# Three products of u and delta per sample move from GpSimd to VectorE, and two weighings move back

**Profiler page.** One profiled execution on the slowest core, in us unless ns is written; L12 is line 12 of the kernel. 1 busy time (PEld: TensorE's weight loads), 2 busy tenths in 40 slices (PEclk: granted clock), 3 DMA queues, 4 the chain that ended last, 5 costly groups with the idle time before them and its releaser, 6 DMA issues. The chain is left out here.

```text
span 5853.7 us, 54902 instructions
## 1 busy us (share of the span) xinstructions
PE 5084.6 (87%) x11424; PEld 2072.0 (35%) x11424; DVE 5131.9 (88%) x4064; ACT 3321.3 (57%) x3938; POOL 5402.2 (92%) x2340
## 2 busy tenths in 40 slices
PE   5889988888988888898988888888888889888788
PEld 2333333333333333333333333333333333333232
DVE  4899989889998989899998899999888999988794
ACT  3566556656565556656555665655565665555340
POOL 4999999999999999999999999999999999999600
PEclk8999999999999999999999999999999999998996
DMA  4544444455354444544444454444445444454316
GB/s 111 125 121 101 122 122 127 101 122 131 94 127 119 123 107 114 136 101 120 114 123 115 106 136 108 114 117 123 121 103 129 119 102 121 122 127 101 96 39 175
DMA packets 289693, 678.66 MB, mean 116 GB/s; under 512 B 126836, under 2 KB 127380, under 8 KB 287092
## 3 DMA queue, kind: packets, MB, share of 16 engines
q1 hardware_dynamic: 285876, 666.67, 45.6%
q10 hardware_dynamic: 3520, 9.44, 0.5%
HBM read 575.66 MB, written 48.23 MB: 107 GB/s over the span
## 5 line engine op out<-in xcount | busy, mean ns | idle before, releaser
L783 POOL TENSOR_TENSOR state<-du,bt 128x1024 f32<-128x1024 f32 x1536 | 3593.5, 2369 | 28.6 <-PE ypsum L505 28.6
L505 PE MATMUL ypsum<-state,ident 128*128 128x512 f32 x6144 | 3004.8, 629 | 298.1 <-POOL state L793 206.0
L738 ACT ACTIVATE decay<-delta,aneg 128x1024 f32<-128x1024 f32 x1536 | 1694.1, 1109 | 1030.0 <-DVE state L971 793.8
L965 DVE TENSOR_TENSOR_SCAN decay<-decay,state 128x1024 f32<-128x1024 f32 x832 | 1900.0, 2284 | 172.5 <-ACT decay L738 151.4
L505 PEld LDWEIGHTS ypsum<-state,ident 128*128 128x128 f32 x6144 | 1208.3, 202 | 1866.5 <-issue 1515.6
L793 POOL TENSOR_TENSOR state<-state,ct 128x1024 f32<-128x1024 f32 x704 | 1667.6, 2369 | 1.6 <-DVE state L965 1.6
L965 DVE TENSOR_TENSOR_SCAN state<-decay,state 128x1024 f32<-128x1024 f32 x704 | 1605.7, 2281 | 70.8 <-ACT decay L738 70.6
L971 DVE TENSOR_TENSOR state<-decay,ct 128x1024 f32<-128x1024 f32 x832 | 1017.2, 1223 | 136.8 <-DMA ct<-bc_d 70.7
L390 PE MATMUL mm<-xpad,r 96*96 96x512 f32 x1152 | 529.7, 596 | 1.6 <-DVE xr L863 0.9
L500 PE MATMUL ypsum<-yn,ident 128*128 128x512 f32 x384 | 263.4, 823 | 212.3 <-ACT yn L677 209.8
L390 PE MATMUL mm<-yn,selj 128*96 128x512 f32 x768 | 341.6, 594 | 8.1 <-DMA dft<-in_dft 7.2
(11 more groups left out here) (189 smaller groups left out, 3232.2 us busy)
## 6 DMA issues: line engine op xcount, KB each, us to landing
bt<-bc_d SPq DMA_DIRECT2D x2048, 128.0 KB, 3.0
ct<-bc_d SPq DMA_DIRECT2D x2048, 128.0 KB, 4.1
du<-r SPq DMA_DIRECT2D x192, 128.0 KB, 2.3
bc_d<-r SPq DMA_DIRECT2D x64, 256.0 KB, 3.0
xin<-in_x SPq DMA_DIRECT2D x33, 384.0 KB, 3.8
du<-xrev SPq DMA_DIRECT2D x96, 128.0 KB, 2.3
du<-xwrap SPq DMA_DIRECT2D x96, 128.0 KB, 2.4
x3d<-x SPq DMA_DIRECT2D x32, 384.0 KB, 3.5
```

What stands on the lines that cost most here:

```text
L505: last = nc.tensor.matmul(ypsum[:, HALF * h:HALF * (h + 1)], ident[:, :], state[u % STATE_RING][:, HALF * h:HALF * (h + 1)], start=(m == 0 ...
L738: nc.scalar.activation(decay[u % DECAY_RING][:, :], delta[:, j, :], ACT.Exp, scale=aneg[:, j, n:n + 1]).then_inc(exp_done, 1)
L783: nc.gpsimd.tensor_tensor(state[u % STATE_RING][:, :], du[:, j, :], bt[m][:, :], ALU.mult).then_inc(dbu_done, 1)
L965: V.tensor_tensor_scan(h if pool_weighs(u) else d, d, h, 0.0, ALU.mult, ALU.add).then_inc(scan_done, 1)
```

**Starting point.**

| | before |
|---|---|
| time of the profiled execution | 5855.58 us |
| its span | 5853.7 us |
| GpSimd (POOL) busy | 5402.2 us, 92% |
| VectorE (DVE) busy | 5131.9 us, 88% |
| TensorE (PE) busy | 5084.6 us, 87% |
| ScalarE (ACT) busy | 3321.3 us, 57% |
| GpSimd busy from 2000 to 3000 us | 992.94 us |
| VectorE busy from 2000 to 3000 us | 906.66 us |

**Task.**

```python
delta = jax.nn.softplus(dts + dt_projs_bias[None, :, :, None])
...
def step(h, inp):
    d, u, Bt, Ct = inp
    dA = jnp.exp(d[..., None] * A)
    h = dA * h + (d * u)[..., None] * Bt[:, :, None, :]
    y = jnp.einsum('bkdn,bkn->bkd', h, Ct)
    return (h, y)
```

**Patch.** The three products per sample are made by VectorE, in slots 82, 94 and 10, after the softplus sums of the same block in slots 78, 90 and 5. GpSimd no longer makes them, and weighs all 24 odd units, 11 and 35 among them, where VectorE weighed those two before.

```diff
-PRE_V = gn_v(1) + [...] + gn_v(2) + ["s1", "b1", "dl0", "dl1"]
+PRE_V = gn_v(1) + [...] + gn_v(2) + ["s1", "b1", "dl0", "du0", "dl1", "du1"]
-PRE_G = ["du0", "du1"]
-LATE_V = ["dl2"]
+LATE_V = ["dl2", "du2"]
-LATE_G = ["du2"]
...
-AT = {... 'pool': {'du2': 22, 'du0': 80, 'du1': 92}, 'dve': {... 'dl2': 5, 'dl0': 78, 'dl1': 90}}
+AT = {... 'dve': {... 'dl2': 5, 'dl0': 78, 'dl1': 90, 'du0': 82, 'du1': 94, 'du2': 10}}
...
 def pool_weighs(u):
-    return u % 2 == 1 and u not in (11, 35)
+    return u % 2 == 1
...
                 if half == 0 and m == 0:
-                    wait_step(pool, preg if j < 2 else lateg, b, f"du{j}")
+                    wait_step(pool, prev if j < 2 else latev, b, f"du{j}")
...
-            def times_delta(steps, vsteps, b, j):
-                wait_step(pool, vsteps, b, f"dl{j}")
-                wait(pool, u_in[j], b * 64 + 64)
-                nc.gpsimd.tensor_tensor(du[:, j, :], du[:, j, :], delta[:, j, :], ALU.mult).then_inc(steps.sem, 1)
...
+            def times_delta(steps, b, j):
+
+                wait_step(dve, steps, b, f"dl{j}")
+                wait(dve, u_in[j], b * 64 + 64)
+                V.tensor_tensor(du[:, j, :], du[:, j, :], delta[:, j, :], ALU.mult).then_inc(steps.sem, 1)
...
                     if s == at[f"dl{j}"]:
                         sum_softplus(prev, prea, b, j)
+                    if s == at[f"du{j}"]:
+                        times_delta(prev, b, j)
...
                 if s == AT["dve"]["dl2"]:
                     sum_softplus(latev, latea, b, 2)
+                if s == AT["dve"]["du2"]:
+                    times_delta(latev, b, 2)
```

More of the change, by code:

```diff
@@ L65 @@
 SOFT = ("ab", "ee", "el")
-PRE_V = gn_v(1) + ["pa", "po", "r1", "rr", "cv0", "cv1"] + gn_v(2) + ["s1", "b1", "dl0", "dl1"]
+PRE_V = gn_v(1) + ["pa", "po", "r1", "rr", "cv0", "cv1"] + gn_v(2) + ["s1", "b1", "dl0", "du0", "dl1", "du1"]
 PRE_A = (["su1"] + gn_a(1) + ["xp", "er", "wl", "w0", "w1"] + gn_a(2) + ["xs0", "xs1", "xs2", "xf0", "xf1", "xs3",
          "xt0", "xt1", "xd"] + [f"{s}{j}" for j in range(2) for s in SOFT])
-PRE_G = ["du0", "du1"]
 PRE_P = ["ga1", "gb1", "r", "w0", "w1", "cv0", "cv1", "ga2", "gb2", "xf0", "xf1", "xt0", "xt1",
          "dt00", "dt01", "dt10", "dt11"]
-LATE_V = ["dl2"]
+LATE_V = ["dl2", "du2"]
 LATE_A = [f"{s}2" for s in SOFT]
-LATE_G = ["du2"]
 LATE_P = ["dt20", "dt21"]
@@ L81 @@
 SLOTS = 2 * UNITS
-AT = {'sync': {'in': 46, 'x3': 56, 'x1': 49, 'u0': 65, 'bc': 74, 'u1': 78, 'u2': 81, 'dt': 71}, 'pe': {'dt20': 0, 'dt21': 1, 'ga1': 4, 'gb1': 8, 'cb0': 9, 'cb1': 11, 'r': 14, 'ga3': 20, 'w0': 19, 'gb3': 22, 'w1': 23, 'cv0': 33, 'l0': 39, 'l1': 43, 'cv1': 48, 'ga4': 49, 'gb4': 51, 'ga2': 54, 'gb2': 55, 'c0': 54, 'c1': 55, 'xf0': 61, 'xf1': 64, 'xt0': 67, 'xt1': 68, 'dt00': 71, 'dt01': 73, 'dt10': 80, 'dt11': 84}, 'act': {'sp20': 3, 'sp21': 4, 'rt1': 8, 'xp': 11, 'er': 14, 'wl': 19, 'w0': 24, 'rt3': 28, 'xw': 33, 'mz0': 34, 'w1': 28, 'mz1': 36, 'ge': 45, 'rt4': 51, 'x4': 54, 'c0': 55, 'rt2': 58, 'c1': 58, 'xs0': 60, 'xs1': 61, 'xs2': 63, 'xf0': 64, 'xf1': 65, 'xs3': 66, 'xt0': 69, 'xt1': 70, 'xd': 73, 'sp00': 79, 'sp01': 81, 'sp10': 88, 'sp11': 90, 'z2': 0, 'z0': 77, 'z1': 82, 'su1': 2, 'sq1': 4, 'sq2': 56, 'sq3': 20, 'sq4': 49}, 'pool': {'du2': 22, 'du0': 80, 'du1': 92}, 'dve': {'nm1': 8, 'cb0': 12, 'cb1': 17, 'wl': 18, 'nm3': 29, 'm0': 36, 'm1': 39, 'cv0': 40, 'x3': 46, 'cv1': 55, 'nm4': 53, 'nm2': 60, 'dl2': 5, 'dl0': 78, 'dl1': 90}}
+AT = {'sync': {'in': 46, 'x3': 56, 'x1': 49, 'u0': 65, 'bc': 74, 'u1': 78, 'u2': 81, 'dt': 71}, 'pe': {'dt20': 0, 'dt21': 1, 'ga1': 4, 'gb1': 8, 'cb0': 9, 'cb1': 11, 'r': 14, 'ga3': 20, 'w0': 19, 'gb3': 22, 'w1': 23, 'cv0': 33, 'l0': 39, 'l1': 43, 'cv1': 48, 'ga4': 49, 'gb4': 51, 'ga2': 54, 'gb2': 55, 'c0': 54, 'c1': 55, 'xf0': 61, 'xf1': 64, 'xt0': 67, 'xt1': 68, 'dt00': 71, 'dt01': 73, 'dt10': 80, 'dt11': 84}, 'act': {'sp20': 3, 'sp21': 4, 'rt1': 8, 'xp': 11, 'er': 14, 'wl': 19, 'w0': 24, 'rt3': 28, 'xw': 33, 'mz0': 34, 'w1': 28, 'mz1': 36, 'ge': 45, 'rt4': 51, 'x4': 54, 'c0': 55, 'rt2': 58, 'c1': 58, 'xs0': 60, 'xs1': 61, 'xs2': 63, 'xf0': 64, 'xf1': 65, 'xs3': 66, 'xt0': 69, 'xt1': 70, 'xd': 73, 'sp00': 79, 'sp01': 81, 'sp10': 88, 'sp11': 90, 'z2': 0, 'z0': 77, 'z1': 82, 'su1': 2, 'sq1': 4, 'sq2': 56, 'sq3': 20, 'sq4': 49}, 'dve': {'nm1': 8, 'cb0': 12, 'cb1': 17, 'wl': 18, 'nm3': 29, 'm0': 36, 'm1': 39, 'cv0': 40, 'x3': 46, 'cv1': 55, 'nm4': 53, 'nm2': 60, 'dl2': 5, 'dl0': 78, 'dl1': 90, 'du0': 82, 'du1': 94, 'du2': 10}}
 MIX_PIECES, CONV_PIECES = 3, 5
@@ L192, in layers_0_to_2 @@
         sum_done, y_out = sem("sum_done"), sem("y_out")
[L193 to L196, removed]
+        prev, prea, prep = (Steps(sem(f"pre_{n}"), s) for n, s in (("dve", PRE_V), ("act", PRE_A), ("pe", PRE_P)))
+        latev, latea, latep = (Steps(sem(f"late_{n}"), s) for n, s in (("dve", LATE_V), ("act", LATE_A), ("pe", LATE_P)))
         pov, poa, pop = (Steps(sem(f"post_{n}"), s) for n, s in
@@ L818, in body @@
                         weigh(i - 1, 1 - p, u - WEIGH_LAG + UNITS)
[L819 to L825, removed]
             for u in range(INPUT_LEAD):
```

**Estimate beforehand.** GpSimd was taken to bound the kernel throughout: 74 us saved against 108 us given back, net +34 us, 5887 us, less a few microseconds hidden in the GpSimd instruction's start, gave 5883 us, range 5772 to 5908.

**Outcome.** Run time went up by 4.1%.

The changed kernel takes 6091.77 us (median of four runs, 6091.29 to 6093.13) against 5851.49 us for the kernel before (median of four as well): 1.0409 times as long, with a 95% interval of 1.0391 to 1.0427. The span of the profiled execution grew from 5853.7 to 6089.5 us, by 235.8 us, 7.4 us for each of the 32 samples.

A forecast was written before the change was run, and what follows sets the result against it.

The forecast's parts named there:

- GpSimd sets the time, and one instruction less per sample gives back 74 us: GpSimd's slots per sample fall from 73 to 72; at 2.31 us over 32 samples, 74 us off the time.
- Three more VectorE passes against two fewer cost nothing by themselves: On VectorE, busy 88% of the span: one more pass of about 1.1 us per sample, by itself costing nothing.
- VectorE and GpSimd get in each other's way with such a pair: The product reads u and delta from SBUF beside GpSimd instructions also reading two SBUF operands; contention was taken as likelier.
- the likelier side: The changed kernel being slower than the one before, given a chance of 0.52.
- They take turns, so that GpSimd stands for each product, 96 x 1.13 = 108 us: At each VectorE product GpSimd stands still 1.13 us: 108 us given back against 74 us gained, net +34 us.
- The one cost that the forecast counted: GpSimd standing still during VectorE's 96 products, 1.13 us each, 108 us in all.
- The strongest way to the other side, products beside GpSimd at no cost, 5779 us,: VectorE's products run without holding up GpSimd, so the 74 us stay gained: 5779 us; chance of faster 0.38.
- The slow end of the range, 5908 us: Upper limit of the time predicted for the whole changed kernel, in a range from 5772 to 5908 us.

**Why the prediction was wrong.**

The kernel became 240 us slower because the product of u and delta, with both operands in SBUF, held up VectorE while GpSimd ran, and with it the scans that GpSimd needed next. With only this product's second operand moved, from a PSUM tile (whose values are not the right ones) to delta in SBUF, the kernel went from 5820.2 to 6131.6 us, by 311 us. A sample has three blocks, and so three such products; weighings are GpSimd's instructions that multiply a scan's result by `ct`.

- **GpSimd sets the time, and one instruction less per sample gives back 74 us: this held.** With the products on VectorE reading PSUM the kernel took 5820 us, 27 us under the 5848 us measured for the old kernel beside it. The saved 74 us are in it; waits for late scans, 37 us more than before, and for TensorE, 15 us more, took most of the gain back.
- **Three more VectorE passes against two fewer cost nothing by themselves: not quite.** In that same run GpSimd waited 39 us before its weighings, where the old kernel had 1.6 us. VectorE's slack over the span did not help where a sample begins; why it is late there was not tried.
- **VectorE and GpSimd get in each other's way with such a pair: this held,** and it made slower the likelier side.
- **They take turns, so that GpSimd stands for each product, 96 x 1.13 = 108 us: this step failed.** GpSimd's own standing was less than that: its instructions became longer by 64 us in all. What was left out is the other engine's wait. VectorE did not get its turn after one GpSimd instruction. For the first block's product it stood through four of them, 10.6 us with the product itself, until GpSimd had nothing released; and GpSimd had run out because the scan it needed lay behind the waiting product. GpSimd then stood 6.9 us in each of 31 samples, 213.8 us in all.
- **That the direction was right is in part luck.** The 64 us by which GpSimd's instructions grew are less than the 74 us saved. The one cost that the forecast counted, at its measured size, would have left the kernel about as fast as before; the waits for held-up scans, which it did not count, made it slower.
- **What sets the size of that loss** was shown by moving it. With this product directly ahead of the scan that GpSimd needs, the wait was 3.4 us and the time 5983 us, 108 us less. With a wait added to GpSimd, so that it pauses just where the product begins, the wait was 1.3 us, and the loss over the old kernel fell from 4.1% to 1.9%, though part of it moved to the third block's products.
- **The strongest way to the other side, products beside GpSimd at no cost, 5779 us,** did not happen: only the 1.2 us products that read PSUM came near it. The slow end of the range, 5908 us, had no term for a queue of scans held up behind a product.

**What to carry to other kernels.**

Before work is moved between VectorE and GpSimd, look where each operand lies: here a pass that reads PSUM ran beside a busy GpSimd in 1.2 us, and the same pass with both operands in SBUF took 4.5 us in the mean. When an engine can be held up, price what stands behind it in its queue, up to the next thing the other engine needs, and not the instruction alone. Where such a pass cannot be avoided, put it where the other engine waits anyway, or give that engine its wait there: an added wait brought this kernel from 4.1% to 1.9% over the old one.

**What the runs showed of the hardware.**

The two engines do not share by halves. While the product stood for 10.6 us, GpSimd's instructions kept their 2.31 us pitch; once the product had begun, the GpSimd instruction beside it took 3.25 to 3.33 us instead of 2.35.

The Trainium skill's SBUF — State Buffer, section Who interferes with whom, says that a VectorE instruction with two SBUF inputs contends with a GpSimd instruction that reads SBUF; the traces agree, 4498 ns against 1194 ns for the product in the same places with one operand moved.

The wait was not bounded by one GpSimd instruction: it lasted 9.2 to 9.6 us at block 0 from the fourth sample on, 1.4 us at block 1 and nothing at block 2, nearly alike from sample to sample. What lets block 1 through at the first change of instruction, where block 0 sees four pass, the runs do not settle. In block 1's case GpSimd's next weighing had been released by the scan just ahead of the product, only 1.3 us before it began. But a late release does not decide it: with the wait added to GpSimd, delayed products of block 2 got their turn at eight weighings that began 0.2 to 0.9 us after the scan that released them, and stood past nine others that began 0.6 to 1.8 us after theirs.
